# A tiled two-layer transformer block: free places for the stages of the first and last tiles in each engine's queue

### What is the reference?

```python
x = _layernorm(x + _L0_attn_ref(x, ...))         # 16 heads in a latent space of 32, rotary, causal softmax
x = _layernorm(x + _L0_xattn_ref(ctx_1024, x, ...))  # linear: q @ (k.T @ v), its own layer norm
x = _layernorm(x + _L0_ffn_ref(x, ...))          # gate and up 704 wide, activations and weights quantized to fp4
x = _layernorm(x + _L1_attn_ref(x, ...))         # causal softmax, and a second product with its residual
x = _layernorm(x + _L1_xattn_ref(x, ctx_1024, mask, ...))  # softmax attention, 1024-wide relu part, two layer norms
x = _layernorm(x + _L1_ffn_ref(x, ...))          # one linear layer, quantized to fp6
```

### What was edited?

The slots and starts are replaced by explicit places: `ORDER_AT` gives each stage one place per tile in its engine's list. For the middle tiles the places advance by a constant (56 for TensorE, 45 for VectorE); for the first and last few tiles they are free. The PSUM bank of a fill becomes one digit per tile, free at the ends as well. `COVERED`, a table with one bit per tile of waits left out because an earlier wait of the same engine implies them, is written anew for the new lists. Four waits between engines are added.

```diff
-SLOTS = dict(
-    PE=dict(v_bias=0, turn_up0=1340, cproj_bias=4139, warm1=6077, l0_project=6248, x0_kv=8380, l0_lat=8504,
...
+ORDER_AT = dict(
+    PE=dict(warm2=0, warm0=1, v_bias=2, l0_project=(3, 13, 32, 63, 111, 166, 222, 279, 334, 390, 446, 502, 558, 614, 671,
+        727), turn_up0=4, l0_lat=(5, 24, 61, 110, 165, 221, 277, 333, 389, 445, 501, 557, 613, 669, 725, 781),
...
+        664, 720, 776, 837, 875, 909, 916), f1_out=(169, 223, 278, 335, 391, 447, 503, 559, 615, 670, 726, 783, 843,
+        877, 910, 917), warm5=782, warm11=813, warm9=827, warm4=832, warm8=833, warm13=835, warm3=836, warm12=857,
+        warm7=862, warm10=880, warm6=901),
+    DVE=dict(quant_up0=0, columns=1, round_up0=2, v_bias=3, quant_up1=4, l0_rope=(5, 20, 57, 91, 134, 178, 223, 268, 313,
+        358, 403, 448, 493, 538, 583, 628), cproj_bias=6, quant_up2=7, x0_kv=(8, 21, 34, 86, 129, 175, 220, 265, 310,
+        355, 400, 445, 490, 535, 580, 625), l0_peaks=(9, 37, 63, 104, 147, 193, 238, 283, 328, 373, 418, 463, 508,
+        553, 598, 643), l0_scores=(10, 31, 65, 101, 146, 189, 234, 279, 324, 369, 414, 459, 504, 549, 594, 640),
+        x0_mix=(11, 33, 74, 121, 162, 207, 252, 297, 342, 387, 432, 477, 522, 567, 612, 661), round_up1=12,
+        round_up2=13, l0_inv=(14, 41, 70, 109, 155, 200, 245, 290, 335, 380, 425, 470, 515, 560, 605, 649),
...
+BANKS = {
...
+    "l0_project.qk": '2435667777777777', "x0_kv.kv": '6446622222222222', "l0_lat.s0": '0000000000000000',
...
 def in_order(engine):
 
-    slot = SLOTS[engine]
-    steps = [(START[t] + slot[stage], t, n, stage) for n, stage in enumerate(STAGES) if stage in slot
-             for t in range(TILES)]
-    steps += [(slot[stage], 0, len(STAGES) + n, stage) for n, stage in enumerate(SETUP_STAGES) if stage in slot]
-    return [(stage, t) for _, t, _, stage in sorted(steps)]
...
+    steps = [(n, stage, t) for stage, places in ORDER_AT[engine].items()
+             for t, n in enumerate(places if isinstance(places, tuple) else (places,))]
+    return [(stage, t) for _, stage, t in sorted(steps)]
...
@@ l0_mix, on GpSimd @@
                 pool.wait_ge(came_x[b], came_by(i, 1, 1))
+                if i > 0:
+                    wait_empty(pool, i - 1, ("f1_out", b, "o"))
                 pool.tensor_tensor(xb_[:, b, :], next_[:, b, :], cproj_bias, ALU.add).then_inc(x_biased, 1)
...
@@ residual, on VectorE @@
+                    if stage == "l0_out" and i > 0:
+                        normed(dve, i - 1, "f1_norm", b)
                     emptied(dve.tensor_tensor(y_[:, b, :], src[:, 0:D], other[:, b, :], ALU.add), i, key)
...
@@ l0_rope, on VectorE @@
+                    if n == 2 and i + b > 0:
+                        dve.wait_ge(k_done, i * GROUP + b)
                     ins = dve.scalar_tensor_tensor(out=rows4(dst), in0=s_banks[:, :, n * P:(n + 1) * P], scalar=bias,
...
@@ x1_mask, on VectorE @@
                 dve.wait_ge(came_mask[h], came_by(i, b // 2 + 1, 2))
+                if i * GROUP + b >= 2:
+                    wait_full(dve, i, ("x1_scores", b - 2, "s3"))
                 dve.tensor_scalar(mask_f[:, h, :], mask_i[:, h, :], 0.0, None, ALU.not_equal)
```

More of the change, by code:

```diff
@@ L67 @@
 PIECES = ("up0", "up1", "up2", "down0", "down1", "last")
-START = (0, 2381, 4750, 7129, 9503, 11883, 14256, 16632, 19008, 21379, 23760, 26136, 28512, 30885, 33264,
-         35642)
-SLOTS = dict(
-    PE=dict(v_bias=0, turn_up0=1340, cproj_bias=4139, warm1=6077, l0_project=6248, x0_kv=8380, l0_lat=8504,
[L74 to L108, removed]
-)
@@ L144 @@
+BANKS = {
[29 rows of a table added]
+}
+def in_order(engine):
+    steps = [(n, stage, t) for stage, places in ORDER_AT[engine].items()
+             for t, n in enumerate(places if isinstance(places, tuple) else (places,))]
+    return [(stage, t) for _, stage, t in sorted(steps)]
+ORDER = {engine: in_order(engine) for engine in ORDER_AT}
 S_BANKS = ["s0", "s1", "s2", "s3"]
@@ L190, in plan_banks @@
     used, where = [0] * 8, {}
-    fills = [(name, name) for name in SETUP_FILLS]
+    fills = [(name, BANKS[name]) for name in SETUP_FILLS]
     for stage, t in ORDER["PE"]:
-        fills += [(name, name) if stage in SETUP_STAGES else ((stage, t, name), stage + "." + name)
+        fills += [(name, BANKS[name]) if stage in SETUP_STAGES else ((stage, t, name), int(BANKS[stage + "." + name][t]))
                   for name in STAGE_FILLS.get(stage, [])]
-    for key, fill in fills:
-        k = BANKS[fill]
+    for key, k in fills:
         where[key] = (k, used[k])
@@ L205 @@
 COVERED = {
[L206 to L210, removed]
@@ L211 @@
-    ("l0_lat", "free.s3"): 0x000e, ("l0_lat", "l0_project.qk"): 0xfffe, ("l0_latent", "free.q"): 0x0003,
-    ("l0_mix0", "free.t0"): 0xffff, ("l0_mix0", "free.t1"): 0xffff, ("l0_mix0", "free.t2"): 0xfffc,
-    ("l0_mix0", "free.t3"): 0xffff, ("l0_mix0", "l0_scores.s2"): 0xffff, ("l0_mix1", "l0_scores.s3"): 0xffff,
-    ("l0_mix2", "l0_scores.s0"): 0xfffc, ("l0_out", "free.o"): 0xffff, ("l0_project", "free.qk"): 0x0002,
-    ("l0_scores", "free.s1"): 0xffff, ("l0_scores", "free.s2"): 0xffff, ("l0_scores", "free.s3"): 0x0003,
@@ L216 @@
-    ("l0_scores", "k_done"): 0xfff0, ("l0_scores", "l0_lat.s3"): 0x0003, ("l0_spread", "free.iv"): 0x0003,
-    ("l0_spread", "inverse"): 0xfffc, ("l0_v", "came_xT"): 0xffff, ("l0_v", "free.v"): 0xc42a,
-    ("l0_value", "free.y"): 0xffff, ("l0_value", "l0_mix0.t0"): 0xffff, ("l0_value", "l0_mix0.t1"): 0xffff,
-    ("l0_value", "l0_mix0.t3"): 0xffff, ("l0_value", "l0_v.v"): 0xfffe, ("l1_back", "free.yb"): 0xffff,
-    ("l1_ma", "free.s0"): 0x7fff, ("l1_ma", "free.s1"): 0xffff, ("l1_ma", "free.s2"): 0xffff,
@@ L221 @@
-    ("l1_ma", "free.s3"): 0xffff, ("l1_ma", "pairs_done"): 0xffff, ("l1_ma_value", "free.y"): 0xffff,
-    ("l1_ma_value", "l1_ma.s0"): 0xffff, ("l1_ma_value", "l1_ma.s1"): 0xffff, ("l1_ma_value", "l1_ma.s2"): 0xffff,
-    ("l1_ma_value", "l1_ma.s3"): 0xffff, ("l1_mix0", "free.t0"): 0xffff, ("l1_mix0", "free.t1"): 0xffff,
-    ("l1_mix0", "free.t2"): 0x8000, ("l1_mix0", "free.t3"): 0x7fff, ("l1_mix0", "l1_scores.s2"): 0xffff,
-    ("l1_mix1", "l1_scores.s3"): 0xfffc, ("l1_out", "free.o"): 0xffff, ("l1_out", "l1_ma_value.y"): 0x7fff,
@@ L226 @@
-    ("l1_project", "free.qk2"): 0x8000, ("l1_scores", "free.s0"): 0xffff, ("l1_scores", "free.s1"): 0xffff,
-    ("l1_scores", "free.s3"): 0xffff, ("l1_scores", "l1q_done"): 0xffff, ("l1_turn_x", "free.xt"): 0xffff,
-    ("l1_value", "free.y"): 0x0001, ("l1_value", "l1_mix0.t1"): 0xffff, ("l1_value", "l1_mix0.t2"): 0xffff,
-    ("l1_value", "l1_mix0.t3"): 0xffff, ("l1_value", "v_copied"): 0xffff, ("x0_attend", "free.o"): 0xfffe,
-    ("x0_attend", "x0_project.q"): 0x0001, ("x0_kv", "free.kv"): 0xfffe, ("x0_mix", "free.m"): 0xffff,
@@ L231 @@
-    ("x0_mix", "x0_kv.kv"): 0xffff, ("x0_project", "free.q"): 0xffff, ("x0_turn_x", "free.xt"): 0x0003,
-    ("x0_turn_x", "normed"): 0xfffe, ("x1_down", "free.o"): 0xffff, ("x1_down", "x1_up.h0"): 0x7fff,
-    ("x1_down2", "x1_up2.h1"): 0x0201, ("x1_keys", "came_ctx"): 0xffff, ("x1_keys", "free.k"): 0xffff,
-    ("x1_mix0", "free.t0"): 0xffff, ("x1_mix0", "free.t1"): 0x7fff, ("x1_mix0", "free.t2"): 0x4000,
-    ("x1_mix0", "free.t3"): 0xffff, ("x1_mix0", "x1_scores.s2"): 0xffff, ("x1_mix2", "x1_scores.s0"): 0xffff,
@@ L236 @@
-    ("x1_mix3", "x1_scores.s1"): 0xffff, ("x1_project", "free.q"): 0xffff, ("x1_scores", "free.s1"): 0xffff,
-    ("x1_scores", "free.s2"): 0xffff, ("x1_scores", "free.s3"): 0x0001, ("x1_scores", "x1_keys.k"): 0xffff,
-    ("x1_turn_h", "affine"): 0x1fff, ("x1_turn_h", "free.xt"): 0x8dea, ("x1_turn_x", "free.xt"): 0x8000,
-    ("x1_up", "free.h0"): 0xf000, ("x1_up", "x1_turn_h.xt"): 0x7fff, ("x1_up2", "free.h1"): 0x8000,
-    ("x1_value", "free.y"): 0xffff, ("x1_value", "x1_mix0.t0"): 0xffff, ("x1_value", "x1_mix0.t2"): 0xffff,
@@ L241 @@
-    ("x1_value", "x1_values.v"): 0xffff, ("x1_values", "came_ctx"): 0xffff, ("x1_values", "free.v"): 0xffff,
+    ("f0_down", "f0_turn_h.t0"): 0x0008, ("f0_down", "free.o"): 0x7fff, ("f0_down2", "f0_turn_h2.t1"): 0x0002,
+    ("f0_turn_h", "dequant"): 0x0002, ("f0_turn_h", "free.t0"): 0x8001, ("f0_turn_h2", "dequant"): 0xfffd,
+    ("f0_up", "f0_turn_x.xt"): 0x0002, ("f0_up", "free.s0"): 0xbff2, ("f0_up", "free.s1"): 0x7fff,
+    ("f0_up2", "f0_turn_x.xt"): 0xffff, ("f0_up2", "free.s3"): 0x8002, ("f1_out", "f1_turn_x.xt"): 0x0fff,
@@ new lines @@
+    ("f1_out", "free.o"): 0xf9fa, ("f1_turn_x", "dequant"): 0x1000, ("f1_turn_x", "free.xt"): 0xd001,
+    ("l0_lat", "free.s0"): 0xfffe, ("l0_lat", "free.s1"): 0xfffe, ("l0_lat", "free.s2"): 0x000c,
+    ("l0_lat", "free.s3"): 0x0007, ("l0_lat", "l0_project.qk"): 0xfffa, ("l0_latent", "free.q"): 0x001a,
+    ("l0_mix0", "free.t0"): 0xfff8, ("l0_mix0", "free.t1"): 0xfffe, ("l0_mix0", "free.t2"): 0xffeb,
+    ("l0_mix0", "free.t3"): 0xffef, ("l0_mix0", "l0_scores.s2"): 0xfff8, ("l0_mix1", "l0_scores.s3"): 0xffff,
@@ new lines @@
```

(37 more changed lines are left out.)

138 lines of the change are left out of this document (134 added, 4 removed), and 44 rows, old and new, of the table BANKS.

### What did one profiled run look like?

The page is one execution under the profiler, slowest core; times in us unless marked ns, Lnnn a source line. Parts: engine busy times, 40 slices in busy tenths (PEclk is TensorE's granted clock), DMA queues, the critical chain, the costliest instruction groups (busy, mean ns, idle before and its releaser), DMA issues.

```text
span 923.9 us, 29437 instructions
## 1 busy us (share of the span) xinstructions
PE 827.3 (90%) x11910; PEld 661.0 (72%) x11910; DVE 712.0 (77%) x1619; ACT 637.5 (69%) x2507; POOL 300.6 (33%) x554
## 2 busy tenths in 40 slices
PE   4576789999999999999999999999999999988873
PEld 3454567777878787878788787878787877867642
DVE  6886586878797878878787978788787878786552
ACT  2434669595968688786959686877869686856541
POOL 1121222233243434243333434342433334242221
PEclk8888999999999999999999999999999999999997
DMA  9300200000100000000001000000000000000000
GB/s 327 142 6 10 94 9 22 2 25 2 36 2 27 12 17 17 13 19 8 28 2 33 9 25 11 22 16 7 20 8 28 11 7 11 11 7 6 9 1 12
DMA packets 24440, 24.87 MB, mean 27 GB/s; under 512 B 2304, under 2 KB 22640, under 8 KB 24176
## 3 DMA queue, kind: packets, MB, share of 16 engines
q1 hardware_dynamic: 24304, 22.98, 7.6%
HBM read 18.80 MB, written 2.10 MB: 23 GB/s over the span
## 4 chain that ended last, share of the span: by engine, by line
PE 67%; ACT 18%; DVE 8%; POOL 3%; issue 2%; DMA 1%; SPq 0%; DVEq 0%; POOLq 0%; ACTq 0%
PE bank L1284 39%; PE s_tile L1284 21%; ACT prob L771 9%; PE bank L1405 3%; PE bank L1495 2%; ACT k_ L804 2%; POOL rstd L638 1%; DVE rope_ L1051 1%; ACT probT L710 1%; ACT x_ L819 1%; DVE stats L1001 1%; DVE y_ L1014 1%; ACT cross_ L795 1%; PE bank L1525 1%; ACT xt_ L856 1%
## 5 line engine op out<-in xcount | busy, mean ns | idle before, releaser
L771 ACT ACTIVATE prob<-s_tile,low 128x128 f32<-128x128 f32 x768 | 273.2, 402 | 6.6 <-DVE low L1059 6.5
L771 ACT ACTIVATION_READ_ACCUMULATOR prob<-s_tile,low 128x1 f32 x768 | 186.0, 242 | 0.0
L1059 DVE TENSOR_REDUCE low<-s_tile 128x4 f32<-128x512 f32 x192 | 121.1, 680 | 19.8 <-PE s_tile L1284 19.8
L636 POOL TENSOR_TENSOR var_eps<-mean_var,rsq 128x1 f32<-128x1 f32 x144 | 31.3, 218 | 267.3 <-DVE mean_var L1003 267.3
L710 ACT ACTIVATE probT<-bank 128x512 f32<-128x512 f32 x192 | 99.7, 618 | 24.0 <-PE bank L1495 23.9
L638 POOL TENSOR_TENSOR rstd<-var_eps,rsq 128x1 f32<-128x1 f32 x144 | 87.2, 606 | 11.3
L710 ACT ACTIVATE xt_<-bank 128x256 f32<-128x256 f32 x64 | 24.6, 384 | 87.5 <-PE bank L1405 87.3
L1284 PE MATMUL bank<-w_gu,xt_ 128*128 128x352 f32 x256 | 78.4, 459 | 0.6 <-ACT xt_ L710 0.6
L1495 PE MATMUL bank<-cst,prob 32*128 32x32 f32 x3072 | 61.6, 225 | 19.0 <-ACT prob L771 12.8
L1495 PEld LDWEIGHTS bank<-cst,prob 32*128 32x128 f32 x3072 | 54.0, 138 | 32.5 <-ACT prob L771 15.0
L673 POOL TENSOR_TENSOR k_<-q_,q_scale 128x256 f32<-128x256 f32 x32 | 19.8, 620 | 176.2 <-DVE q_ L962 176.2
(11 more groups left out here) (200 smaller groups left out, 1948.9 us busy)
## 6 DMA issues: line engine op xcount, KB each, us to landing
xtin<-in_xT SPq DMA_DIRECT2D x16, 128.0 KB, 2.3
next_<-in_x SPq DMA_DIRECT2D x16, 128.0 KB, 6.8
ct_<-in_ctxT SPq DMA_DIRECT2D x16, 128.0 KB, 7.5
w<-in_w SPq DMA_DIRECT2D x2, 1024.0 KB, 6.7
out<-x_ SPq DMA_DIRECT2D x16, 128.0 KB, 1.9
next_<-x_ SPq DMA_DIRECT2D x16, 127.0 KB
rowt<-in_rows SPq DMA_DIRECT2D x1, 1664.0 KB, 9.0
w<-in_gate_up SPq DMA_DIRECT2D x2, 512.0 KB, 6.5
```

The lines of the kernel that those rows point to most:

```text
L636: pool.tensor_tensor(var_eps[:, b:b + 1], mean_var[:, b, 1:2], rsq[:, 0:1], ALU.add) .then_inc(eps_in, 1)
L771: ins = act.activation(prob[:, r, c * P:(c + 1) * P], bank[r][:, c * P:(c + 1) * P], ACT.Exp, bias=low[:, b, at0:at0 + 1], accum_out=sums[ ...
L1059: dve.tensor_reduce(low[:, b, 4 * r:4 * r + 4], rows4(src[:, :]), AX_X, ALU.max, negate=True)\
```

### What were the times without the change?

| what | value |
| --- | --- |
| time, median of 3 (us) | 929.88 |
| lowest and highest (us) | 924.61, 930.07 |
| time of the profiled execution (us) | 925.68 |
| its span in the trace (us) | 923.9 |
| matmuls on TensorE, busy (us) | 827.3 |
| VectorE, ScalarE, GpSimd, busy (us) | 712.0, 637.5, 300.6 |

### What was predicted before the run?

TensorE was taken to bind the middle, single-tile chains the ends. Of about 55 us open idle, 9.3 and 8.4 us cannot go, leaving 37.8; half, 19 us, off 929.9 gives 911 us, between 890 and 932.

### What happened to the run time?

The edit saved 0.97% of the run time.

The changed kernel took 917.46 us (median of 5 runs, 916.6 to 921.44) beside 926.6 us for the kernel before; the ratio is 0.9903, with a 95% interval from 0.9875 to 0.9931. So the change gave about 9 us, or 0.97%. The kernel before is given here by five executions; the 929.88 us from which the forecast started was the median of the first three.

The account below looks back on a forecast made before the run.

Parts of the forecast that it names:

- The likeliest case: Whole kernel: faster by over 1%, chance 0.62, beside 0.25 for within 1% and 0.13 for slower by over 1%.
- Nothing in the middle: Between 400 and 520 us matmuls are busy 115.00 of 120 us and all queues keep their order; no gain expected.
- The added waits are free: Added semaphore waits are on work of earlier tiles and should cost nothing.
- The wait of 5.6 us for the dequantized levels can be covered by another tile's matmuls: In the fill, the 5.6 us wait for dequantized hidden levels can be covered if another tile's matmuls stand ahead in the queue.
- The waits for the first weights: At the start, TensorE's 9.3 us wait comes before any tile is at work, so it cannot go.
- for the last tile's levels: At the end, the 8.4 us wait for dequantized levels belongs to the last tile alone, so it cannot go.
- On VectorE tile 0's first stages move ahead, and the softmax starts earlier: In the fill, tile 0's rotation, scores and peaks precede rounding of later weight pieces; first tiles' softmax should start earlier, unsized.
- Half of 37.8 us of open idle time, 19 us, most of it in the fill: At both ends, 37.8 us of TensorE idle time stand open; half, 19 us, was counted on, mostly in the fill.
- The clock: Granted clock read as 0.84 and 0.89 in the first 100 us, 1.00 in the middle; no gain assigned.
- The strongest way to the other side: At the ends, a later tile's stage holds an in-order queue: two more 8.4 us waits, nothing gained, 947 us; slower 0.13.

Follow-up runs that it names:

- the head alone: Kernel before with old lists, only the set-up and tile 0 up to its first scores in the new order, four added waits in: 927.01 us, ratio 0.9991.

### Why was the prediction right in its direction and too large in its size?

The forecast was 911 us, 19 us less; measured were 917.5 us, 9 us less. The range, 890 to 932 us, held the outcome, but it would have held no change at all too. The likeliest case was put at faster by over 1%; the measured 0.97%, with an interval from 0.69% to 1.25%, leaves open on which side of that line it lies. By the gain 9.9 us are missing, by the time only 6.5: the forecast started from 929.9 us, where five executions give 926.6, and these 3.3 us are luck. The main cause of the gain is that TensorE has 8.5 us less idle time in the fill (48.45 to 39.97 us up to the same piece of work in the middle), because stages of tile 1 run while tile 0 waits. With tile 1's rotation alone put back behind tile 0's cross attention the kernel took 927.8 us, and with tile 1's weighing of the values put back behind tile 0's down projection 930.9 us; the changed kernel took 917.5 us. In both, TensorE's idle time up to that piece was back at the old level (48.3 and 47.9 us).

- *Nothing in the middle.* Right: ten tiles took 505.50 and 505.58 us.
- *The added waits are free.* Right: with the new fill and all four waits, and the old drain, the kernel took 921.4 us, 5.2 us ahead by the middle, with the same time per tile (505.47 us for ten).
- *The wait of 5.6 us for the dequantized levels can be covered by another tile's matmuls.* Right: it is gone, and putting the three covering stages of tile 1 (its spread, weighing and output projection) back behind it brought a wait of 5.24 us back. The forecast did not name the other wait that went, 5.4 us of tile 0's first mix for a turned piece of weights; no run put that one back by itself. The waits for the first weights (8.7 us) and for the last tile's levels (9.2 us) stayed, as forecast.
- *On VectorE tile 0's first stages move ahead, and the softmax starts earlier.* It does (32.52 instead of 37.79 us), but alone that gives no time. With the new order of the set-up and of tile 0 up to its first scores alone the softmax started 2.9 us early, the early start was lost by the first residual, with VectorE's rounding and quantizing of weights ahead of it and TensorE waiting 4.2 us for a rounded piece, and the time was 927.0 against 927.2 us. Moving tile 0's inverse ahead on VectorE as well gave 930.0 us: the inverse came 2.8 us earlier, the first residual did not, and TensorE waited 2.5 us more for VectorE behind it.
- *Half of 37.8 us of open idle time, 19 us, most of it in the fill.* This is the term that was mis-sized. Of the idle time 8.5 us went in the fill; 1.9 us of that were paid back as longer busy time, and 6.55 us were left. The drain gave 1.9 us. With the new drain put aside, the new fill alone took 921.4 against 927.2 us, so by the times the fill gave 5.8 us and the drain the rest. A half was a guess that no row carried; that the idle time left has no ready work of another tile to fill it is likely, but was not shown.
- *The clock.* The forecast read it (0.84 and 0.89 in the first 100 us) but had no term for it in its sum. The new drain reached the last tile's scores in 4.1 us less, and then 2.2 us were given back, at a mean clock of 0.70 instead of 0.85 in the last stretch, since of the old list's six warm groups behind the last tile's scores the new list has left one there. With four warm groups added in that stretch the kernel took 914.2 us, and the stretch 42.07 instead of 45.41 us. That part of the gap to the forecast, some 3 us, is shown; the rest is idle time that the new lists did not remove.
- *The strongest way to the other side,* a later tile's stage holding the queue, did not come in the change, but a partial change met it: with the whole set-up stretch in the new order and the rest old, tile 0's second up projection waited 3.4 us for exponentials of tile 1, and the kernel took 935.7 us.

What stays open: how the 6.55 us of the fill divide among single moves. The pieces do not add to it (1.5 us by the middle for the head alone, then losses), while undoing two moves cost 21.8 us, since each also unsettles the lists around it.

### What carries over to other kernels?

Compare two orders by TensorE's idle time up to a piece of work that both have in their steady part, and look for a wait at the head of an in-order queue with ready work of another tile behind it. Such lists are fitted to each other over all engines: a part taken over alone can be slower than either whole. After the ends are repacked, look at the granted clock of the last stretch again: here filler put back into the waits of the last tile's own chain gave 3.2 us.

### What did the runs show of the hardware?

The granted clock of the changed kernel fell some 40 us before the end. Windows of the changed kernel near the end:

```profile
870.00:880.00 10.00, 5.62 (x112) 4.09 (x110) 6.37 (x15) 8.13 (x39) 2.64 (x6) 0.91 0.01 2
880.00:890.00 10.00, 8.35 (x49) 5.24 (x49) 5.42 (x15) 1.40 (x4) 3.16 (x7) 0.50 0.00 0
```

and with the four warm groups:

```profile
870.00:880.00 10.00, 8.84 (x127) 5.07 (x125) 5.85 (x14) 8.13 (x40) 2.26 (x5) 1.00 0.01 2
880.00:890.00 10.00, 7.58 (x70) 5.54 (x71) 5.93 (x17) 2.21 (x6) 3.82 (x8) 1.00 0.01 2
```

In the changed kernel TensorE was busy for 5.62 us between 870 and 880 us, the clock fell there, and it was at its lower level, 1.2 GHz, all through the next 10 us. With the four groups it was busy for 8.84 us, and the clock stayed at 2.4 GHz. At the lower level the last weighing of the values took 1.93 us, at the higher 1.08. The Trainium skill, TensorE: Matmul & The Clock Gate, section "What's actually happening", says that the clock is set to full or half rate by how busy the engine has been of late. The fall between 870 and 880 us agrees with it; that the clock then stayed low through 10 us in which the engine was busy for 8.35 us is not explained by these windows. In the fill the clock fell as well, in both kernels (0.75 and 0.73 between 35 and 60 us), and in the changed one alone between 100 and 110 us (0.50 beside 1.00). The kernel before runs a warm group at 100.3 us, which the changed one has at its start. But the kernel with only the head in the new order, which has none there either, kept 1.00, so the cause of that drop is open. No run here held the clock up in the fill, so its price there is not known.
